# Attention scores as three products of split halves, the halves made in a ring of four slots

**Profile.** One profiled execution on the slowest core, in us unless ns is written; L12 is line 12 of the kernel. 1 busy time (PEld: TensorE's weight loads), 2 busy tenths in 40 slices (PEclk: granted clock), 3 DMA queues, 4 the chain that ended last, 5 costly groups with the idle time before them and its releaser, 6 DMA issues. The chain is left out here.

```text
span 2660.3 us, 52451 instructions
## 1 busy us (share of the span) xinstructions
PE 2557.5 (96%) x15138; PEld 2148.1 (81%) x15138; DVE 1308.5 (49%) x3664; ACT 1330.4 (50%) x3855; POOL 756.4 (28%) x724
## 2 busy tenths in 40 slices
PE   6999999999999899999999999999999989999998
PEld 4555887788777798899999999999999877777776
DVE  5434555555530455555565555655555546222321
ACT  2223666666642455565665656656556554322231
POOL 5401777677760122112212211211221110010101
PEclk9999999999999999999999999999999999999999
DMA  3211333333343688888888888888888865232230
GB/s 116 83 55 56 95 95 96 110 95 95 95 135 117 216 268 266 273 274 269 284 268 273 273 274 273 274 278 268 275 279 273 291 213 191 79 102 95 79 118 20
DMA packets 366637, 484.67 MB, mean 182 GB/s; under 512 B 35553, under 2 KB 274401, under 8 KB 363889
## 3 DMA queue, kind: packets, MB, share of 16 engines
q1 hardware_dynamic: 310768, 315.59, 38.0%
q0 software_dynamic: 37376, 134.76, 14.6%
q10 hardware_dynamic: 18432, 33.56, 3.4%
HBM read 391.50 MB, written 92.27 MB: 182 GB/s over the span
## 5 line engine op out<-in xcount | busy, mean ns | idle before, releaser
L1067 PE MATMUL psS<-kst,qst 128*128 128x288 f32 (+1 forms) x2048 | 556.6, 395 | 13.0 <-DMA qst<-qT_dram 10.7
L1100 PE MATMUL psO<-pT,vst 128*128 128x128 f32 x4096 | 540.7, 275 | 0.0
L1215 DVE TENSOR_SCALAR p_sb<-p_sb,rtot 128x512 f32<-128x512 f32 x512 | 264.5, 517 | 536.6 <-PE psS L1067 534.4
L1146 ACT ACTIVATE pT<-psTp 128x512 f32<-128x512 f32 x512 | 305.6, 597 | 402.2 <-PE psTp L1085 377.6
L1100 PEld LDWEIGHTS psO<-pT,vst 128*128 128x128 f32 x4096 | 497.5, 192 | 0.0
L1132 ACT ACTIVATE p_sb<-p_sb,negm 128x544 f32<-128x544 f32 x512 | 383.2, 748 | 101.4 <-DVE negm L1202 72.5
L1067 PEld LDWEIGHTS psS<-kst,qst 128*128 128x128 f32 x2048 | 351.9, 192 | 69.0 <-DMA qst<-qT_dram 7.8
L1202 DVE CUSTOM_DVE_ANT_0 p_sb<-psS,mask 128x544 f32<-128x544 f32 x512 | 366.2, 715 | 6.1 <-PE psS L1067 6.1
L48 PE MATMUL psP<-whi,xThi 128*128 128x512 f32 x768 | 315.5, 411 | 12.5 <-ACT stage L833 8.8
L1085 PE MATMUL psTp<-ident,p_sb 128*128 128x128 f32 x2048 | 307.1, 273 | 0.0
L50 PE MATMUL psP<-whi,xTlo 128*128 128x512 f32 x768 | 302.2, 394 | 0.0
(11 more groups left out here) (178 smaller groups left out, 3351.6 us busy)
## 6 DMA issues: line engine op xcount, KB each, us to landing
kst<-kT_dram SPq DMA_DIRECT2D x1024, 128.0 KB
qT_dram<-stage SPq DMA_DIRECT2D x128, 256.0 KB, 2.3
qst<-qT_dram SPq DMA_DIRECT2D x64, 512.0 KB
oT_dram<-oT ACTq DMA_DIRECT2D x128, 256.0 KB, 4.0
raw<-oT_dram SPq DMA_DIRECT2D x32, 1024.0 KB, 5.9
wraw<-wqkv_dram SPq DMA_DIRECT2D x12, 1024.0 KB, 5.1
kTn_dram<-stage SPq DMA_DIRECT2D x32, 256.0 KB, 2.3
vn_dram<-stage SPq DMA_DIRECT2D x32, 256.0 KB, 2.0
```

The lines of the kernel that those rows point to most:

```text
L1067: mm = pe.matmul(psS[l % 2][:, cols].rearrange("p (k n) -> p k n", n=PSIZE), qst[i][:, h * ROWS:(h + 1) * ROWS], kst[i][:, some, h, :], st ...
L1100: mm = pe.matmul(out[:, l % G4, :], vst[i][:, c, h * HD:(h + 1) * HD], pT[l % 4][:, c * P:(c + 1) * P], start=(l % G4 == 0 and c == 0), st ...
L1146: nc.scalar.activation(pT[l % 4][:], psT[l % 2][:], ACT.Copy).then_inc(pT_ready, 1)
L1215: nc.vector.tensor_scalar(p_sb[:, h, 0:L], p_sb[:, h, 0:L], rtot[:, h:h + 1], None, ALU.mult)\
```

**Timings so far.**

- time, median of 3 (lowest, highest): 2664.57 us (2661.57, 2671.44)
- the profiled execution: its own time, its span: 2662.13 us, 2660.3 us
- PE busy: 2557.5 us (96%)
- PE weight load busy: 2148.1 us (81%)
- VectorE (DVE) busy: 1308.5 us (49%)
- ScalarE (ACT) busy: 1330.4 us (50%)
- GpSimd (POOL) busy: 756.4 us (28%)
- granted TensorE clock, mean: 0.99
- attention: first and last score product start: 884.0 us, 2177.7 us

**Computes.**

```python
def _L1_cond_ref(x, Wq, Wk, Wv, Wo, q_norm_w, k_norm_w, k_cache, v_cache, block_table, cache_seqlens):
    ...
    D, HQ, HK = (128, 32, 8)
    PAGES, PSIZE, NPP = (64, 32, 16)
    ...
    q = _rope(q, pos)
    k = _rope(k, pos)
    L = NPP * PSIZE
    kc = k_cache[block_table].reshape(bsz, L, HK, D)
    vc = v_cache[block_table].reshape(bsz, L, HK, D)
    k_all = jnp.concatenate([kc, k], axis=1)
    v_all = jnp.concatenate([vc, v], axis=1)
    valid_c = jnp.arange(L)[None, :] < cache_seqlens[:, None]
    valid = jnp.concatenate([valid_c, jnp.ones((bsz, seqlen), dtype=bool)], axis=1)
    rep = HQ // HK
    k_all = jnp.repeat(k_all, rep, axis=2)
    v_all = jnp.repeat(v_all, rep, axis=2)
    scores = jnp.einsum('bqhd,bkhd->bhqk', q, k_all) * SCALE
    scores = jnp.where(valid[:, None, None, :], scores, -1e+30)
    probs = jax.nn.softmax(scores, axis=-1)
    o = jnp.einsum('bhqk,bkhd->bqhd', probs, v_all)
    o = o.reshape(bsz, seqlen, HQ * D)
    return jnp.einsum('bse,de->bsd', o, Wo)
...
x = x + _L0_ffn_ref(_L0_cond_ref(...), ...)
x = x + _L1_ffn_ref(_L1_cond_ref(x, ...), ...)
```

**Change tried.** Every score product, before one float32 product of queries and keys, becomes three float32r products, high times high, high times low, low times high (split3, unchanged, shown below the diff). ScalarE copies the keys of a step (128x544) to float32r into one of four slots, seven steps ahead of the step that it works on; VectorE subtracts that copy from the keys for the low part, six steps ahead. For the queries, four steps at a time (128x512), ScalarE makes the high half, eight steps ahead, and GpSimd the low half by a subtraction. SyncE loads the next keys and queries into a buffer when the low parts of its last step are made, where it waited for the last score product before.

```diff
--- before.py
+++ after.py
@@ -889,6 +889,7 @@
     CH = L // P
     QUADS = STEPS // G4
     W = L + S
+    SLOTS = 4
     BANK = 512
     CUT = NPB // 2 * PSIZE
     FIRST = BANK + CUT - W
@@ -905,6 +906,10 @@
         kst = [t["kst0"], sb("kst1", [P, NPB, HK, PSIZE])]
         vst = [t["vst0"], sb("vst1", [P, CH, HK * HD])]
         qst = [sb(f"qst{i}", [P, HK * ROWS]) for i in range(2)]
+        khi = sb("khi", [P, SLOTS, W], F32R)
+        klo = sb("klo", [P, SLOTS, W], F32R)
+        qhi = [sb(f"qhi{i}", [P, HK * ROWS], F32R) for i in range(2)]
+        qlo = [sb(f"qlo{i}", [P, HK * ROWS], F32R) for i in range(2)]
         vnew = sb("vnew", [P, HK // G4, G4, HD])
         rows = [sb(f"rows{i}", [P, CH], I32) for i in range(2)]
         mask = [sb(f"mask{i}", [P, W]) for i in range(2)]
@@ -929,6 +934,10 @@
         zeroed = sem("a_zeroed")
         rows_ready = sem("a_rows_ready")
         mask_ready = sem("a_mask_ready")
+        high_ready = sem("a_high_ready")
+        low_ready = sem("a_low_ready")
+        qhi_ready = sem("a_qhi_ready")
+        qlo_ready = sem("a_qlo_ready")
         s_mm = sem("a_s_mm")
         s_ready = sem("a_s_ready")
         e_ready = sem("a_e_ready")
@@ -959,7 +968,9 @@
         def _(sp):
             pages = [sp.alloc_register(f"page{k}") for k in range(NPP)]
             used = sp.alloc_register("used")
+            quads = sp.alloc_register("quads")
             sp.reg_mov(used, 0)
+            sp.reg_mov(quads, NH // G4)
 
             def batch(g, j, early=False):
 
@@ -967,7 +978,9 @@
                 if not early:
                     sp.reg_add(used, used, NH)
                     sp.wait_ge(zeroed, 1)
-                    sp.wait_ge(s_mm, used)
+                    sp.wait_ge(qlo_ready, quads)
+                    sp.wait_ge(low_ready, used)
+                    sp.reg_add(quads, quads, NH // G4)
                 if not zero(b):
 
                     sp.load(pages, d["table"].rearrange("(o n) -> o n", o=1)[:, bass.ds(b * NPP, NPP)])
@@ -1035,6 +1048,15 @@
                 nc.gpsimd.indirect_dma_start(vst[i][:, c, :], None, d["v"],
                                              bass.IndirectOffsetOnAxis(rows[i][:, c:c + 1], 0)).then_inc(v_in[i], 16)
 
+            def queries(g, l):
+
+                i, cols = l // NH % 2, slice(l % NH * ROWS, (l % NH + G4) * ROWS)
+                pool.wait_ge(qhi_ready, g * QUADS + l // G4 + 1)
+                nc.gpsimd.tensor_tensor(qlo[i][:, cols], qst[i][:, cols], qhi[i][:, cols].bitcast(F32), ALU.subtract)\
+                    .then_inc(qlo_ready, 1)
+
+            queries(0, 0)
+            queries(0, G4)
             values(0, 1, True)
             for c in range(1, CH):
                 gather(1, c)
@@ -1046,6 +1068,8 @@
                             values(g, l // NH + 1)
                         elif l % NH < CH:
                             gather((l // NH + 1) % 2, l % NH)
+                    if l % G4 == G4 - 1 and (l + NH < STEPS or not last):
+                        queries(g, l - G4 + 1 + NH)
 
             groups(pool, group)
 
@@ -1058,14 +1082,15 @@
                     pe.wait_ge(s_ready, m - 1)
                 if l % G4 == G4 - 1 and not zero(m, G4):
                     pe.wait_ge(pTn_ready, g * QUADS + l // G4)
-                if h == 0:
-                    turn = g * (BT // 2) + l // NH // 2 + 1
-                    pe.wait_ge(q_in[i], 16 * turn)
-                    pe.wait_ge(k_in[i], 16 * NPB * turn)
+                if h % G4 == 0:
+                    pe.wait_ge(qlo_ready, g * QUADS + l // G4 + 1)
+                pe.wait_ge(low_ready, m + 1)
                 for cols, some in ((slice(FIRST, BANK), slice(0, NPB - NPB // 2)),
                                    (slice(BANK, BANK + CUT), slice(NPB - NPB // 2, NPB))):
-                    mm = pe.matmul(psS[l % 2][:, cols].rearrange("p (k n) -> p k n", n=PSIZE),
-                                   qst[i][:, h * ROWS:(h + 1) * ROWS], kst[i][:, some, h, :], start=True, stop=True)
+                    row = slice(h * ROWS, (h + 1) * ROWS)
+                    part = slice(some.start * PSIZE, some.stop * PSIZE)
+                    mm = split3(pe, psS[l % 2][:, cols], (qhi[i][:, row], qlo[i][:, row]),
+                                (khi[:, l % SLOTS, part], klo[:, l % SLOTS, part]), True, True)
                 mm.then_inc(s_mm, 1)
 
             def transposes(g, l, last=False):
@@ -1125,6 +1150,25 @@
 
         @block.scalar
         def _(act):
+            def high(g, l):
+
+                m, i, h = g * STEPS + l, l // NH % 2, l % NH
+                if h == 0:
+                    act.wait_ge(k_in[i], 16 * NPB * (g * (BT // 2) + l // NH // 2 + 1))
+                if not zero(m, SLOTS):
+                    act.wait_ge(s_mm, m - SLOTS + 1)
+                nc.scalar.activation(khi[:, l % SLOTS, :].rearrange("p (k n) -> p k n", n=PSIZE), kst[i][:, :, h, :],
+                                     ACT.Copy).then_inc(high_ready, 1)
+
+            def queries(g, l):
+
+                m, i, cols = g * STEPS + l, l // NH % 2, slice(l % NH * ROWS, (l % NH + G4) * ROWS)
+                if l % NH == 0:
+                    act.wait_ge(q_in[i], 16 * (g * (BT // 2) + l // NH // 2 + 1))
+                if not zero(m, 2 * NH):
+                    act.wait_ge(s_mm, m + G4 - 2 * NH)
+                nc.scalar.activation(qhi[i][:, cols], qst[i][:, cols], ACT.Copy).then_inc(qhi_ready, 1)
+
             def exps(g, l):
 
                 m, h = g * STEPS + l, l % NH
@@ -1145,8 +1189,14 @@
                     act.wait_ge(pv_mm, m - 3)
                 nc.scalar.activation(pT[l % 4][:], psT[l % 2][:], ACT.Copy).then_inc(pT_ready, 1)
 
+            queries(0, 0)
+            queries(0, G4)
+            for l in range(SLOTS):
+                high(0, l)
             for l in range(AHEAD - 1):
                 exps(0, l)
+                if l < AHEAD + TURNED - SLOTS:
+                    high(0, l + SLOTS)
             for k in range(TURNED):
                 probs_out(0, k)
 
@@ -1162,6 +1212,10 @@
                     if l % G4 == 1 and not zero(g * STEPS + l, G4):
 
                         send(g, l // G4 - 1)
+                    if l + AHEAD + TURNED < STEPS or not last:
+                        high(g, l + AHEAD + TURNED)
+                    if l % G4 == 0 and (l + NH < STEPS or not last):
+                        queries(g, l + NH)
 
             def send(g, q):
                 quad = g * QUADS + q
@@ -1186,6 +1240,14 @@
                     dve.wait_ge(s_ready, b * NH - NH)
                 nc.vector.tensor_scalar(mask[i][:, 0:L], t["key_no"][:],
                                         t["cached"][:, bass.ds(b, 1)], MASKED, ALU.is_ge, ALU.mult).then_inc(mask_ready, 1)
+
+            def low(g, l):
+
+                m, i, h = g * STEPS + l, l // NH % 2, l % NH
+                dve.wait_ge(high_ready, m + 1)
+                nc.vector.tensor_tensor(klo[:, l % SLOTS, :].rearrange("p (k n) -> p k n", n=PSIZE), kst[i][:, :, h, :],
+                                        khi[:, l % SLOTS, :].rearrange("p (k n) -> p k n", n=PSIZE).bitcast(F32),
+                                        ALU.subtract).then_inc(low_ready, 1)
 
             def scores_done(g, l):
 
@@ -1233,15 +1295,19 @@
             nc.vector.memset(mask[1][:, L:W], 0.0).then_inc(mask_ready, 1)
             cached_keys(0, 0)
             for l in range(AHEAD):
+                low(0, l)
                 if l > 1:
                     norm(0, l - 2, True)
                 else:
                     scores_done(0, l)
                 least(0, l)
+            low(0, AHEAD)
 
             def group(g, last):
                 for l in range(STEPS):
                     ahead = l + AHEAD < STEPS or not last
+                    if l + AHEAD + 1 < STEPS or not last:
+                        low(g, l + AHEAD + 1)
                     if l + AHEAD - 2 < STEPS or not last:
                         norm(g, l + AHEAD - 2, ahead)
                     if ahead:
```

**Estimate beforehand.** The prediction took the bound to pass from TensorE to ScalarE: 2.42 us a step against 2.52, times 512, saves 51 us, less some 3 us at the start, giving 2616 us, with a range of 2555 to 2670 us.

**After the run.** New time over old: 1.046, so slower.

The changed kernel takes 2789.8 us (median; 2782.1 to 2791.4) beside 2667.7 us of the kernel before on the same chip: the ratio is 1.046, with an interval of 1.044 to 1.048. That is 4.6% slower, 122 us, where 2616 us and a faster kernel were forecast. The profiled execution took 2788.5 us, its span 2786.5 us.

The account below looks back on a forecast made before the run.

Parts of the forecast that it names:

- TensorE bounds the attention, and the three products make its part 2.33 us a step: In the attention, TensorE is busy 398.6 of 400 us; float32r scores cut its need from 2.52 to about 2.33 us a step.
- the 0.72 that were set as the most: On TensorE, three float32r products of 544 columns take about 0.72 us a step at most, against 0.91 for float32 scores.
- ScalarE becomes the next bound at 2.4 us: In the attention, ScalarE's 1.51 us plus copies of 0.65 and 0.15 make 2.31, with small gaps about 2.4 us a step.
- VectorE, put at 2.2 us: In the attention, VectorE's 1.49 us a step plus a 544-column subtraction of at most 0.72 us make 2.2 us.
- GpSimd's subtraction is off the path: In the attention, GpSimd's subtraction for the queries' low halves adds nothing to the step time.
- The slower way that was named: Late query loads for ScalarE and in-order waits stretch an attention step to 2.6 us, 2705 us in all; slower: chance 0.14.
- The forecast of 51 us: Over 512 attention steps, 2.42 us a step against 2.52 saves 51 us; some 3 us go back at the start.

**Why the prediction was wrong.**

**The main cause.** The change is slower by 122 us because of two stops that no sum of busy times shows. First, the low halves of the queries stand in GpSimd's program behind four value gathers of about 1.25 us each, so TensorE waits for them, 37 times and 56.2 us in all, and the other engines behind it: with the subtraction moved ahead of three of those gathers, and nothing else, the kernel took 2724.3 us instead of 2789.8. Second, the added instructions moved and lengthened VectorE's loop, whose code is now fetched anew when it jumps back to its start: 96 packets on the DMA queue that carries instructions instead of 29, and 37.5 us, at the 13 jumps between its 14 passes, in which VectorE stands and waits for no semaphore. With 24 small instructions put ahead of the loop, and nothing else, 30 packets were left, that idle time was gone, and the kernel took 2737.6 us. With both edits it took 2647.6 us, 0.7% faster than the kernel before the change. So the two together are more than the whole loss. Why together they give 24 us more than 65 and 52 was not measured.

The Trainium skill (Runtime: NRT & Kernel Launch, section Instruction fetch mechanics) says that the code of an engine comes in 16 KiB blocks, that a window holds two of them, and that a taken branch to a place outside the window has to wait for a fetch. The traces agree that a jump back can wait for a fetch, and that it depends on where the loop lies: the 67 packets more, some 8 KB each, are about five for each of the 13 jumps, and a loop of unchanged length has neither them nor the stops once it is moved. The sizes of block and window no run here shows.

**TensorE bounds the attention, and the three products make its part 2.33 us a step: right.** With all halves made once and no keys loaded TensorE was full, at 2.34 us a step. The six products cost TensorE 0.76 us a step, a little over the 0.72 that were set as the most, where the float32 product took 0.92.

**ScalarE becomes the next bound at 2.4 us: wrong, mis-sized.** In the kernel with both edits ScalarE was busy 334 us of 400 over 163.2 steps (3305 records of 20.25 a step), 2.05 us a step and not 2.31. The added copies cost the 0.65 and 0.62 us that were assumed, but consecutive instructions of ScalarE overlap in their records (a 128x544 copy from 1500.90 for 0.65 us, the next start at 1501.44), so durations must not be summed onto a union: all records of ScalarE in that stretch add up to 391 us where it was busy 334. VectorE, put at 2.2 us, was the fuller one: 373 us of 400, or 2.29 us. But that counts work alone; the stops of its loop, 37.5 us in the changed kernel, stood in no term of the sum.

**GpSimd's subtraction is off the path: wrong, the step that failed first.** It was put at nothing, with no reason but that its engine had room; it takes 1.3 us in four steps. What counts is when it comes: in GpSimd's program it stands behind four gathers that begin only when the sequence before is done, and TensorE waited 56.2 us for it. It also holds up VectorE while it runs: from 1400 to 1600 us VectorE's scale took 1.47 us on average where it met a subtraction and 0.49 elsewhere, the keys' subtraction 1.26 and 0.72. But that collision alone is no main cause: in the kernel with both edits it is still there, 0.19 us a step, and that kernel is faster than the one that makes the low halves on VectorE without any collision (2693.9 us). What the collision still costs was not isolated; with the low halves on VectorE ScalarE waits longer for loads, too, so the two kernels differ in more than the collision.

The Trainium skill (SBUF — State Buffer, section Who interferes with whom) says that VectorE and GpSimd share a pair of ports under a lock, so that one of them stands still; that a scale by a scalar can take it, a subtraction of two SBUF tensors meets GpSimd's reads, and an instruction with at most one SBUF input outside the two-port modes is free of it. The traces agree: the copy out of PSUM takes 0.69 us with or without a subtraction beside it.

**The slower way that was named: a real wait, not the cause.** The prediction feared that the queries' loads, needed eight steps ahead, come too late. ScalarE waits for them 46.7 us in the whole changed kernel. Between 930 and 2150 us it waits 81.7 us with the low halves on VectorE (2693.9 us) and 82.4 us with the low halves made once (2742.7 us), but 21.3 us with both edits (2647.6 us). It did not set the loss of the change, which the two edits removed with SyncE's program as it was. What the wait costs where GpSimd subtracts nothing, and what makes it grow there, no run isolates.

**What the sum left out: the loads.** With all halves made once at the start, and so no work on them in the loop, the products alone took 2673.6 us, no gain over the kernel before, though TensorE's own work is 82 us shorter by the starts of its products (an estimate, 0.16 us in each of 512 steps): it waited 41 us for the new values and 17 us for the queries. Without the keys' loads the same products took 2569.9 us. Before the change DMA was busy 0.85 of the time at 274 GB/s; that row stood beside the full TensorE and was not read as the bound next in line. The forecast of 51 us stood on less room than it assumed: the kernel with both edits, too, needed 2.45 us a step, at 280 GB/s, as the products alone did. Whether the loads or VectorE, busy 373 of 400 us, hold it there was not tested.

**What to carry to other kernels.**

When work moves to an engine with spare time, look for what stands before it in that engine's program and for what that waits: the place in the order decides, not the busy share. After any change of a long loop compare the packets of the instruction queue and the idle time on "issue" of each engine; where they jump, moving the loop by a few instructions tells in one run what it costs. And ask which bound comes next before crediting a saving: here the loads stood right behind TensorE.

**What the runs showed of the hardware.**

- A loop's place in the program was worth 52 us: 24 instructions of VectorE ahead of it took the instruction packets from 96 to 30. A part of the price is TensorE's clock: after one such stop it was granted 0.52 for 7 us, following 5 us in which TensorE was busy for 2.73. Within 8 us after 12 of the 13 stops there are 4 us with a granted clock of 0.50 to 0.53, the lower level of 1.2 GHz; after the one at 1792 us it stayed at 1.00.
- A scale of VectorE that takes 0.49 us elsewhere took 2.18 us where it overlapped a subtraction of GpSimd recorded with 1.28 us, while copies out of PSUM kept their 0.69 us.
- Six float32r products of 288 and 256 columns take 0.84 us from the first start to the start of what follows: 0.22 us from the first to the second, 0.12 to 0.13 us for each of the others. But the first starts 0.81 us after the eight value products ahead of it, where anything else starts 0.89 us after them, so the six cost TensorE 0.76 us.
